# Two semaphores for the scan of half 0 in an LSTM step: the o products of half 1 wait for one of them

**Trace summary.** One profiled execution on the slowest core, in us unless ns is written; L12 is line 12 of the kernel. 1 busy time (PEld: TensorE's weight loads), 2 busy tenths in 40 slices (PEclk: granted clock), 3 DMA queues, 4 the chain that ended last, 5 costly groups with the idle time before them and its releaser, 6 DMA issues.

```text
span 487.0 us, 31352 instructions
## 1 busy us (share of the span) xinstructions
PE 479.6 (98%) x13148; PEld 441.2 (91%) x13148; DVE 370.4 (76%) x2742; ACT 265.7 (55%) x1869; POOL 7.3 (2%) x19
## 2 busy tenths in 40 slices
PE   8999999999999999999999999999999999999996
PEld 6889999999999999999999999999999999999885
DVE  7678777777777777777777777777777777777775
ACT  3656555565555555565565555555565565555553
POOL 6000000000000000000000000000000000000000
PEclk9999999999999999999999999999999999999999
DMA  6000000000000000010000000000000000000000
GB/s 228 15 4 5 4 26 4 13 17 5 24 5 26 3 5 26 3 27 4 14 16 5 26 4 26 3 5 27 3 26 5 14 15 5 14 5 15 3 5 25
DMA packets 5662, 8.58 MB, mean 18 GB/s; under 512 B 624, under 2 KB 5008, under 8 KB 5520
## 3 DMA queue, kind: packets, MB, share of 16 engines
q1 hardware_dynamic: 5360, 6.44, 4.4%
q10 hardware_dynamic: 160, 0.14, 0.1%
HBM read 4.48 MB, written 2.10 MB: 13 GB/s over the span
## 4 chain that ended last, share of the span: by engine, by line
PE 96%; DVE 1%; ACT 1%; issue 1%; DVEq 0%
PE ig_ps L812 37%; PE fo_ps L812 27%; PE ig_ps L728 10%; PE fo_ps L728 6%; PE ig_ps L817 5%; PE side_ps L743 3%; PE fo_ps L817 3%; PE ig_ps L737 1%; PE side_ps L708 1%; PE side_ps L746 1%; PE side_ps L909 1%; PE fo_ps L737 1%; DVE chunk_max L428 0%; ACT scan_in L329 0%; ACT so L333 0%
## 5 line engine op out<-in xcount | busy, mean ns | idle before, releaser
L812 PE MATMUL ig_ps<-H_hi,wh_hi 128*128 128x32 f16 x2550 | 246.5, 181 | 0.0
L812 PE MATMUL ig_ps<-H_hi,wh_lo 128*128 128x32 f16 x2550 | 242.6, 180 | 0.0
L812 PE MATMUL fo_ps<-H_hi,wh_hi 128*128 128x32 f16 x1530 | 183.6, 184 | 2.2 <-ACT ig_ps L348 0.2
L812 PE MATMUL fo_ps<-H_hi,wh_lo 128*128 128x32 f16 x1530 | 176.9, 180 | 0.0
L812 PEld LDWEIGHTS ig_ps<-H_hi,wh_hi 128*128 128x128 f16 x2550 | 166.5, 96 | 0.4
L812 PEld LDWEIGHTS ig_ps<-H_hi,wh_lo 128*128 128x128 f16 x2550 | 156.3, 96 | 0.0
L812 PE MATMUL ig_ps<-H_lo,wh_hi 128*128 128x32 f16 x1275 | 147.6, 176 | 0.0
L325 ACT ACTIVATE forget<-fo_ps 128x16 f32<-128x16 f32 x255 | 46.7, 183 | 182.2 <-PE fo_ps L817 182.2
L812 PEld LDWEIGHTS fo_ps<-H_hi,wh_hi 128*128 128x128 f16 x1530 | 108.8, 96 | 35.8 <-DVE H_hi L483 32.4
L817 PE MATMUL ig_ps<-H_lo,wh_hi 128*128 128x8 f16 x1275 | 140.9, 167 | 0.0
L812 PEld LDWEIGHTS fo_ps<-H_hi,wh_lo 128*128 128x128 f16 x1530 | 114.4, 97 | 0.0
(11 more groups left out here) (131 smaller groups left out, 844.8 us busy)
## 6 DMA issues: line engine op xcount, KB each, us to landing
out_dram<-o_sb SPq DMA_DIRECT2D x16, 128.0 KB, 2.3
x_in<-in_x_dram SPq DMA_DIRECT2D x15, 128.0 KB, 2.7
wh_sb<-in_L_cond_Wh_dram SPq DMA_DIRECT2D x2, 512.0 KB, 4.7
wx_sb<-in_L_cond_Wx_dram SPq DMA_DIRECT2D x2, 512.0 KB, 6.4
w_sb<-in_L_cond_weight_dram SPq DMA_DIRECT2D x1, 256.0 KB, 6.9
x_in<-in_x_dram ACTq DMA_DIRECT2D x1, 128.0 KB, 5.7
bias_rows<-in_L_cond_b_dram SPq DMA_DIRECT2D x3, 4.0 KB
cond_sb<-in_cond_dram ACTq DMA_DIRECT2D x1, 8.0 KB
```

The source lines that it names most:

```text
L812: return nc.tensor.matmul(to[:, window, :], w[:, k, cols], part[k][:, s % WIN], start=False, stop=True, skip_group_check=True)
```

**Old kernel.**

| what | us |
|---|---|
| median of 3 runs | 488.88 (488.84 to 489.16) |
| the profiled execution's own time | 488.91 |
| its span in the trace | 487.0 |
| TensorE busy | 479.6 (98%) |
| VectorE busy | 370.4 (76%) |
| ScalarE busy | 265.7 (55%) |
| granted TensorE clock, mean | 0.999 of full speed |

**Computes.**

```python
def step(carry, xw_t):                 # 256 steps, one after the other
    prev_h, prev_c = carry
    a = xw_t + prev_h @ Wh             # (8, 256) @ (256, 1024)
    i = sigmoid(a[:, :H]); f = sigmoid(a[:, H:2*H])
    o = sigmoid(a[:, 2*H:3*H]); g = tanh(a[:, 3*H:])
    next_c = f * prev_c + i * g
    next_h = o * tanh(next_c)
    return (next_h, next_c), next_h
...
x = x + lstm(x, cond, Wx, Wh, b)
ys = cond / 16
x = x + ((x * ys[:, None]) @ W1) * rsqrt((ys*ys) @ (W1*W1) + 1e-8)[:, None]
```

**Change tried.** The semaphore of half 0, raised by `kept` and by the activation of i and g, becomes two semaphores. The scan of half 0 waits for both, the o products of half 1 for the activation alone. `FILL` has other steps and counts.

```diff
-FILL = {11: 2, 22: 6, 33: 9, 44: 12, 55: 12, 66: 8, ...}
+FILL = {10: 5, 19: 13, 29: 13, 39: 12, 49: 10, 59: 11, ...}
...
-        cell_terms = [sem(f"cell_terms{h}") for h in HALVES]
+        kept0_ready = sem("kept0_ready")
+        ig0_ready = sem("ig0_ready")
+        cell1_terms = sem("cell1_terms")
...
                     nc.scalar.activation(gates_of(scan_in[r], h), ig_ps[q][h][:, 0:2, s, :], ACT.Tanh,
-                                         scale=unscale_reg).then_inc(cell_terms[h], 1)
+                                         scale=unscale_reg).then_inc(cell1_terms if h == 1 else ig0_ready, 1)
...
-                for h in HALVES:
-                    nc.vector.tensor_tensor(slot(scan_in[r][:, h, 1], 2), forget[r][:, h], slot(cells[r][h], 2),
-                                            ALU.mult).then_inc(cell_terms[h], 1)
+                nc.vector.tensor_tensor(slot(scan_in[r][:, 0, 1], 2), forget[r][:, 0], slot(cells[r][0], 2),
+                                        ALU.mult).then_inc(kept0_ready, 1)
+                nc.vector.tensor_tensor(slot(scan_in[r][:, 1, 1], 2), forget[r][:, 1], slot(cells[r][1], 2),
+                                        ALU.mult).then_inc(cell1_terms, 1)
...
-                dve.wait_ge(cell_terms[h], 2 * (t + 1))
+                if h == 0:
+                    dve.wait_ge(kept0_ready, t + 1)
+                    dve.wait_ge(ig0_ready, t + 1)
+                else:
+                    dve.wait_ge(cell1_terms, 2 * (t + 1))
                 nc.vector.tensor_tensor_scan(cells[1 - r][h], scan_in[r][:, h, 0], scan_in[r][:, h, 1], 0.0,
                                              ALU.mult, ALU.add).then_inc(c_ready[h], 1)
...
-                        pe.wait_ge(cell_terms[0], 2 * (t + 1))
+                        pe.wait_ge(ig0_ready, t + 1)
```

More of the change, by code:

```diff
@@ L23 @@
 WARM_UPS = (7, 1, 3)
-FILL = {11: 2, 22: 6, 33: 9, 44: 12, 55: 12, 66: 8, 77: 12, 88: 11, 99: 8, 110: 13, 121: 10, 132: 9, 143: 13, 154: 8, 165: 11, 176: 11, 187: 9, 198: 12, 209: 9, 220: 11, 231: 12, 242: 8, 253: 9}
+FILL = {10: 5, 19: 13, 29: 13, 39: 12, 49: 10, 59: 11, 69: 12, 79: 13, 89: 10, 99: 9, 109: 13, 119: 12, 129: 9, 139: 11, 149: 12, 159: 13, 169: 10, 179: 9, 189: 13, 199: 12, 209: 9, 219: 11, 229: 12, 239: 13, 249: 10}
 def lstm_modulated_residual(
@@ L367, in _ @@
                 act.wait_ge(first_ig_summed[h], 1)
-                nc.scalar.activation(gates_of(scan_in[0], h), ig_ps[0][h][:, 0:2, 0, :], ACT.Tanh).then_inc(cell_terms[h], 1)
+                nc.scalar.activation(gates_of(scan_in[0], h), ig_ps[0][h][:, 0:2, 0, :], ACT.Tanh).then_inc(cell1_terms if h == 1 else ig0_ready, 1)
                 rescale(ig_ps[0][h][:, 0:2]).then_inc(ig_rescaled[h], 1)
@@ L845, in recurrence @@
                     pe.wait_ge(ig_rescaled[1], 1)
-                pe.wait_ge(cell_terms[1], 2 * t)
+                pe.wait_ge(cell1_terms, 2 * t)
                 hi(G, 1, 0)
```

**Predicted.** The chain from H_hi through f's sigmoid, forget product, scan and tanh bounds most steps, TensorE's queue the modulation-product steps. A 1.2 us gain there, with a nearly free added wait, led to 487.9 us, between 486.8 and 493.5.

**Effect.** Run time stayed within half a per cent, down by 0.41%.

The kernel after takes 486.85 us (486.59 to 487.53, 6 runs), the kernel before 488.86 us beside it. The ratio is 0.9959, with a 95% interval of 0.9946 to 0.9971: 2.0 us faster. The execution that was profiled took 487.53 us, the longest of the six, so the two traces show less of the gain than the medians do.

The account below looks back on a forecast made before the run.

Parts of the forecast that it names:

- About 0.03 us earlier per step: On TensorE, o products of half 1 no longer wait for the forget product: about 0.03 us gained per step.
- 1.2 us from the product steps, nothing from the others: Four steps of sixteen with modulation products gain at most about 0.02 us each, 1.2 us over 15 blocks; elsewhere TensorE idles longer.
- The sum: Forecast total: 1.2 us gained in steps with modulation products, against a nearly free added VectorE instruction; forecast time 487.9 us.
- the forecast mechanism: TensorE skips waiting for the forget product, which pays where its own queue ends the step: 1.2 us in modulation-product steps.
- The added wait costs nearly nothing, as one wait is passed in the shadow of the other: On VectorE ahead of the scan: the activation is done long before the forget product, so the second wait costs nearly nothing.
- the way to the slower side: Forget-product wait as separate instruction before the scan: 14 ns in 255 steps, about 491.3 us; three times that, 498; slower chance 0.36.
- The chain had no slack to take it: At the scan on VectorE: tanh follows its end by 0.03 us, so what delays the scan delays the chain.

**Why the prediction was right, and where it was off.**

The main cause: TensorE no longer waits for the forget product before the o products of half 1. It starts them 37 ns and its side work 51 ns earlier in each step, and that ends the steps in which its own queue was the limit: the four of each sixteen with modulation products fall from 1.8372 to 1.8192 us, about as short as the others, where the chain from H_hi through the activation of f, the scan and tanh to the next H_hi is the limit. With that start alone, through one semaphore that the activation raises by 2, the kernel took 487.60 us against 488.89. With VectorE's new instruction and the new `FILL` table of empty instructions but without the earlier start it took 488.99. With three of the four products left out of the kernel before it took 488.39 against 489.27, by itself most of what the change gains in these steps.

- "About 0.03 us earlier per step": measured 37 ns at the o products. Not foreseen were the 14 ns that the group gets shorter by following without a break.
- "1.2 us from the product steps, nothing from the others": the product steps gave 1.08 us in the trace, so the mechanism and the place were right. The others gave 0.32 us, 0.002 us a step, and the first block 0.14 us. These were set at zero; with three of the products left out both before and after, the 0.002 us did not appear, and kernels with the same chain differ by as much from one another (1.8166 to 1.8207 us). Where it comes from stays open.
- The sum was too small: its 1.2 us give 487.7, the forecast was 487.9, and 2.0 us less were measured (486.85), 0.05 us inside the lower edge of the range. The trace accounts for 1.54 us, of which the forecast mechanism gave 1.08. The profiled execution of after was the longest of its six, up to 0.9 us above the others, and this part was not seen in any trace. So the direction and the place were foreseen, but that the median still fell into the range was in part luck.
- "The added wait costs nearly nothing, as one wait is passed in the shadow of the other": right. The scan starts 0.418 us after the activation of f before and 0.419 after, and the new instruction, which waits for the activation of i and g, starts 57 ns before the forget product ends. With a second wait that is over earlier still, and without the earlier start of TensorE, the ratio to before was 1.0001.
- The price of the way to the slower side, 14 ns as for an empty instruction, or three times that: mis-sized. With two waits of which the one for the forget product was written later, so that it is held on the instruction of its own, the scan came 68 ns later and the kernel took 504.81 us. The chain had no slack to take it, as was said.
- The `FILL` table had no term in the sum. That was the missing step: the change with the `FILL` table of before took 489.13 us against 489.27. In its trace VectorE stopped in five single steps, up to 0.3 us, in front of a scan, which cost 1.36 us; the other executions were 0.9 us or more longer still, and that part was not seen. The gain needs the earlier start and a table that keeps such stops off the chain; the new table without the earlier start brings none.

**What to carry to other kernels.**

Ask of each wait on the busiest engine which of the producers behind its semaphore it really needs; a few tens of ns pay only in the steps where that engine's own queue is the last to end, so look for these steps by their length. When an instruction needs two waits, have the one that ends last held by the instruction itself (here: written first) and the early one on the instruction ahead of it, and read in the trace whether it came out so. After each change in an instruction stream look for single long steps with idle time under "issue": one added instruction a step can shift such stops onto the chain and eat the gain.

**What the runs showed of the hardware.**

- Of two waits written ahead of the scan on VectorE, the later written stood on a semaphore instruction of its own in every kernel here with two such waits, whichever wait it was. Reached early it cost nothing measurable (ratio 1.0001); reached last it made the scan 68 ns later. The Trainium skill, page Perfetto Trace Analysis, section Identifying Dependency Chains, says that extra waits may be put on semaphore instructions in front of an instruction; the counts agree (308 more, 256 of them waits).
- With an activation that raises a semaphore by 2 instead of 1, its own wait stood on a semaphore instruction of ScalarE, 255 more in the program, and the activation started 69 ns later (0.169 instead of 0.100 us after the activation of f).
- After a wait, TensorE's second matmul followed the first by 39 ns instead of 25.
- Nine stops of 0.12 to 0.3 us were seen, five on VectorE with the old `FILL` table and one more instruction a step, four on ScalarE with 255 more instructions. Behind each of them a packet of 8 KB on the instruction queue q14 started 0.64 to 0.69 us after the start of the held instruction.
